# A gating product moved from VectorE to GpSimd in a selective scan

## The diff under test

The product moves to GpSimd. ScalarE adds the one in a second operation (lift), which reads the gate in PSUM and writes the new SBUF buffer s_G. The gate of tile k now waits for the lift of tile k-1 instead of the product, and the lift of tile k waits for the product of tile k-1. On ScalarE the lift of tile k+1 is issued after the gate of tile k+1 and before the copies and the decay that follow. On GpSimd the product of tile k is issued first in step k, then the output of tile k-1, then the source of tile k+1. Before the first lift ScalarE waits for a transfer of the stage before.

```diff
+        s_G = m.take(QUAD * SEG)
...
             def gate(x):
                 until(act, "logsum", x.k + 1)
-                until(act, "inp", x.k)
+                until(act, "lift", x.k)
                 apart(act)
                 nc.scalar.activation(x.body(psG), x.body(s_L[x.L]), ACT.Tanh, scale=0.5,
                                      bias=vec[:, V_LE:V_LE + 1]).then_inc(S["gate"], 1)
+
+            def lift(x):
+                until(act, "gate", x.k + 1)
+                until(act, "inp", x.k)
+                apart(act)
+                nc.scalar.activation(x.body(s_G), x.body(psG), ACT.Identity, bias=1.0).then_inc(S["lift"], 1)
...
             gate(X[0])
             log_tail(X[0])
+            for s in range(2):
+                act.wait_ge(bc_kept[s], 24 * B)
+            lift(X[0])
             for k in range(K_LOOP):
...
                     gate(X[k + 1])
                 if k + 1 < NS:
                     log_tail(X[k + 1])
+                if k + 1 < K_LOOP:
+                    lift(X[k + 1])
                 if k:
                     put(X[k - 1], 0)
...
-            def gated(x):
-                until(dve, "gate", x.k + 1)
-                until(dve, "src", x.k + 1)
-                nc.vector.scalar_tensor_tensor(x.body(s_w[x.w]), x.body(psG), 1.0, x.body(s_w[x.w]), ALU.add,
-                                               ALU.mult).then_inc(S["inp"], 1)
...
             for k in range(K_LOOP):
-                gated(X[k])
                 if k + 1 < K_LOOP:
                     clip(X[k + 1], 16, 32)
...
+            def gated(x):
+
+                until(pool, "lift", x.k + 1)
+                until(pool, "src", x.k + 1)
+                apart(pool)
+                nc.gpsimd.tensor_tensor(x.body(s_w[x.w]), x.body(s_G), x.body(s_w[x.w]), ALU.mult).then_inc(S["inp"], 1)
...
             for k in range(K_LOOP):
-                if k + 1 < K_FIRST:
-                    source(k + 1)
+                gated(X[k])
                 if k:
                     output(X[k - 1])
-                if K_FIRST <= k + 1 < K_LOOP:
+                if k + 1 < K_LOOP:
                     source(k + 1)
```

More of the change, by code:

```diff
@@ L593, in build_program @@
         X_LO, X_HI, X_POS, X_R, X_J, X_JV, X_H, X_T, X_V = range(9)
-        S = {n: sem(f"scan_{n}") for n in ("clip", "src", "out", "logsum", "inp", "state", "decay", "gate", "ltail",
+        S = {n: sem(f"scan_{n}") for n in ("clip", "src", "out", "logsum", "inp", "state", "decay", "gate", "lift", "ltail",
                                            "htail", "wpad", "ysum", "added", "picked")}
@@ L947, in slot @@
                 gate(Y[0])
+                lift(Y[0])
                 for i in range(QUAD):
@@ L952, in slot @@
                         gate(Y[i + 1])
+                        lift(Y[i + 1])
                     if i:
@@ L1126, in slot @@
                 for i in range(QUAD):
-                    gated(Y[i])
                     if i + 1 < QUAD:
@@ L1239, in slot @@
                 for i in range(QUAD):
+                    gated(Y[i])
                     if i + 1 < QUAD:
```

## What the kernel has to compute

```python
dA = jnp.exp(dt[..., None] * A)
dB = dt[..., None] * B_s[:, :, None, :]
def _pscan(a, b):
    s = jnp.exp(jnp.cumsum(jnp.log(jnp.clip(a, 1e-06)), axis=1))
    return s * jnp.cumsum(b / (s + 1e-08), axis=1)
h = _pscan(dA, dB * x_[..., None])
y = jnp.sum(h * C_s[:, :, None, :], axis=-1) + D_skip * x_
```

## Where the time went without the edit

| what | value |
|---|---|
| time, median of 3 runs | 755.98 us (755.65 to 757.01) |
| the profiled execution's own time | 756.35 us |
| its span, first to last instruction | 754.5 us |
| VectorE busy | 474.3 us (63% of the span) |
| ScalarE busy | 334.9 us (44%) |
| GpSimd busy | 314.9 us (42%) |
| TensorE matmuls busy | 518.9 us (69%) |
| chain that ended last, by engine | VectorE 26%, GpSimd 23%, issue 20%, TensorE 18% |

### Profiler output for the unedited kernel

How to read it: one execution, slowest core, us unless ns; L and a number is a source line. 1 busy time by engine, 2 the same in 40 slices (tenths; PEclk the granted TensorE clock), 3 DMA queues, 4 the chain that set the end, 5 groups by cost and what they waited for, 6 DMA issues and landing times.

```text
span 754.5 us, 7950 instructions
## 1 busy us (share of the span) xinstructions
PE 518.9 (69%) x1998; PEld 328.8 (44%) x1999; DVE 474.3 (63%) x1093; ACT 334.9 (44%) x678; POOL 314.9 (42%) x261
## 2 busy tenths in 40 slices
PE   3997787654254437678788886345689787888781
PEld 3765554432132213233355543234466555555561
DVE  0679999998899999997146563456644343333210
ACT  1767777765333324354668875122033232222230
POOL 3000000000565437865043431112358888787875
PEclk9999999886555557999989998555799999999886
DMA  5423432424603034530300000553213333333323
GB/s 172 136 59 93 112 109 80 162 81 118 234 1 111 0 139 136 196 113 0 120 1 0 1 1 0 216 133 97 75 34 48 40 45 43 44 43 44 44 36 28
DMA packets 45952, 59.29 MB, mean 79 GB/s; under 512 B 10294, under 2 KB 38764, under 8 KB 45148
## 3 DMA queue, kind: packets, MB, share of 16 engines
q1 hardware_dynamic: 27808, 40.00, 16.6%
q0 software_dynamic: 12976, 17.99, 12.4%
q10 hardware_dynamic: 5132, 0.89, 0.7%
HBM read 38.25 MB, written 20.47 MB: 78 GB/s over the span
## 4 chain that ended last, share of the span: by engine, by line
DVE 26%; POOL 23%; issue 20%; PE 18%; DMA 6%; ACT 3%; DVEq 1%; SPq 1%; ACTq 0%; POOLq 0%
POOL out L1658 11%; POOL work L1648 5%; DVE work L1014 3%; DVE xs L550 3%; PE psum L227 2%; POOL work L1146 2%; PE psum L1268 2%; PE psum L477 2%; DMA out<-work 2%; DVE xs L1578 2%; DVE work L416 1%; POOL work L1165 1%; PE psum L1697 1%; DVE dt L427 1%; DVE work L402 1%
## 5 line engine op out<-in xcount | busy, mean ns | idle before, releaser
L1658 POOL DMA_INDIRECT out<-xs,work x64 | 100.7, 1574 | 27.3 <-issue 18.6
L1139 POOL TENSOR_TENSOR work<-dtx,work 128x544 f32<-128x544 f32 x16 | 20.3, 1268 | 186.7 <-DMA work<-bc_head 186.7
L1735 ACT ACTIVATE xs<-psum,vec 128x512 f32<-128x512 f32 x64 | 43.9, 687 | 104.2 <-PE psum L1687 102.8
L1635 DVE TENSOR_SCALAR_CACHE_REDUCE work<-psum,work 128x272 f32<-128x272 f32 x64 | 32.0, 501 | 86.7 <-PE psum L1628 86.7
L1648 POOL DMA_INDIRECT work<-x_rows,work x64 | 62.2, 972 | 30.4 <-issue 16.8
L1697 PEld LDWEIGHTS psum<-dt,xs 128*128 128x128 f32 x512 | 69.5, 213 | 3.2 <-issue 0.5
L1697 PE MATMUL psum<-dt,xs 128*128 128x128 f32 x512 | 69.4, 295 | 0.1
L796 PE MATMUL psum<-work,ident 128*128 128x272 f32 x64 | 34.9, 701 | 44.0 <-POOL work L1160 44.0
L871 ACT ACTIVATE psum<-first,vec 128x544 f32<-128x544 f32 (+1 forms) x28 | 24.9, 889 | 80.0 <-DVE first L1000 80.0
L1687 PE MATMUL psum<-work,dt 128*128 128x512 f32 x128 | 59.8, 593 | 0.8 <-DVE work L1638 0.8
L1628 PE MATMUL psum<-work 128*128 128x273 f32 x128 | 41.9, 422 | 11.0 <-DVE work L1618 9.8
(11 more groups left out here) (231 smaller groups left out, 1200.4 us busy)
## 6 DMA issues: line engine op xcount, KB each, us to landing
first<-patches_in SPq DMA_DIRECT2D x16, 432.0 KB, 3.4
dt<-w_in SPq DMA_DIRECT2D x2, 2048.0 KB, 9.6
dt_tab<-dt SPq DMA_DIRECT2D x16, 255.0 KB, 3.5
dt_tab<-dtx SPq DMA_DIRECT2D x16, 255.0 KB, 4.1
work<-bc_tab SPq DMA_DIRECT2D x8, 510.0 KB, 6.7
h_save<-work SPq DMA_DIRECT2D x1, 2176.0 KB, 8.0
work<-bc_head SPq DMA_DIRECT2D x2, 1088.0 KB, 10.4
work<-h_save SPq DMA_DIRECT2D x1, 2176.0 KB, 8.8
```

The lines of the kernel that those rows point to most:

```text
L1658: pool.indirect_dma_start(out, bass.IndirectOffsetOnAxis(ap=idx[:, i:i + 1], axis=0), oute[u % 2][:, j, :], None, compute_op=ALU.add).then ...
L1735: nc.scalar.activation(hid[u % 2][:, f, :], bank[f][:, 0:UNIT], ACT.Gelu, bias=vec[:, V_B1 + u // 2 * FT + f:V_B1 + u // 2 * FT + f + 1]). ...
```

## Timing with the edit

Slower: a run takes 2.2% more time than it did.

The changed kernel takes 771.08 us (770.25 to 776.96, 4 runs) against 756.37 us (755.65 to 757.01, 4 runs) of the kernel before: a ratio of 1.0215, with a 95% interval of 1.0170 to 1.0259. It is slower by about 15 us. Its profiled execution took 771.18 us, with a span of 769.4 us.

A forecast was written before the change was run, and what follows sets the result against it. The prediction took the loop of state scan, decay, clip, log scan, state scan as the bound. Short steps 5.9, long steps 9.6 and gathers 1, less gains of 4.4, made 12 us slower: 768 us, range 761 to 776.

The forecast's parts named there:

- VectorE's product was worth little: Steady scan steps: VectorE's product ran beside ScalarE's decay, so taking it away buys about 0.1 us a step.
- The short steps: Tiles of 544 elements a partition: ScalarE's added operation overruns its 0.27 us idle time, 14 steps of 0.4, 5.9 us slower.
- The long steps and the gathers: Tiles of 1020 elements: added operation costs all of its time, nine steps of 1.07, 9.6 us; GpSimd's gathers 1 us.
- GpSimd's three multiplications: GpSimd's three products a tile take 3.8 and 6.6 us, under the resulting steps of about 4.5 and 8.1 us.
- The steps with the lists: VectorE's live count and slot lists: decay has long ended, so the product's time really goes, about 3 us gained in three steps.
- The start: Start of the scan: the first log scans run ahead, about 1.4 us gained.
- the gains: Scan steps with live count and slot lists, about 3 us, and start of the scan, about 1.4 us: 4.4 us less.
- The rival: ScalarE: the added operation hides in its waits, only the gains stay, about 751.5 us; faster had a chance of 0.07.

## Review

### Why the prediction was right in direction and range, and where its terms were off

**The main cause.** The change costs 15 us mainly because ScalarE's new operation (the lift), which adds the one, is issued between the gate and the decay and delays the decay, and the loop runs through the decay: state scan, decay, clip of the next tile, log scan, state scan. With that operation alone added to the kernel before, and the product left on VectorE, the time went from 756.63 to 769.45 us, and the scan grew by 10.7 of the change's 15.2 us. GpSimd's product alone, without the operation on ScalarE, gave 760.14 us: a smaller second cost, in the steps with gathers and lists and not in a plain step.

**That VectorE's product was worth little.** The prediction said that the product ran beside the decay, so that in a steady step its removal buys about 0.1 us. With the product left out altogether, steps stayed at 4.13 and at 7.00 and 7.12 us, as before, and VectorE stood idle for 0.73 and 1.15 us in its place; the kernel took 753.20 us, 3.4 less than the kernel before beside it. Even the 0.1 us was too much. VectorE had been busy for 56.1 of 58 us in the short tiles, and still it was not what bound the loop.

**The short steps.** Predicted: 14 times 0.4, put at 5.9 us (0.4 as written makes 5.6). Measured: 0.23 in a step, with one step 0.53 longer, 3.64 us in all. The mechanism was right and the term too large: the lift lasts 0.62 us, but the decay could start 0.52 us after the lift's start. And from the start of ScalarE's small copy behind the gate, 0.20 us pass to the lift, where 0.50 us had passed to the decay. From gate to decay it became 1.38 us for 1.16.

**The long steps and the gathers.** Predicted: nine times 1.07 and 1 for the gathers, 10.6 us. Measured: 8.81 us, with 1.00 us in each of five plain steps. The lift of 1.02 us fell whole on the path, because before there was no idle time between the copies and the decay. Two steps behind the last gathers took 1.67 and 1.40 us more than before, one that had been irregular before, 8.91 us, took 8.00, and the last step took 1.66 more: there the state scan, at 368.68 us, waited for the product, which ended at 368.60, past the decay's end at 367.93. So the mechanism held in the plain steps, and the rest came out of irregular steps that the term didn't have. GpSimd's three multiplications took about 3.8 and 6.7 us in a tile, as said (the rows given for it make 3.7 and 6.5).

**The steps with the lists.** Predicted: a gain of about 3 us, since there the decay has long ended. This step failed, and in sign: the stretch became 2.72 us longer. First, the gain had been rated too high: in the kernel before, the decay had long ended in only two of these four steps. In the other two it ended at 263.42 and 287.89 us, just before the clips at 263.45 and 287.92. With the product left out altogether, the two steps became 0.63 and 1.11 us shorter, and the whole stretch 0.91.

Second, VectorE's small operations came to run beside GpSimd's: an addition of one column took 2.10 us for 0.16, a scan over 32 elements 1.11 for 0.22, each ending with the GpSimd operation that had begun before it. With GpSimd's product alone, and no lift, they took 2.09 and 1.08 us as well, so these longer times come with GpSimd's work and not with the lift. The Trainium skill has a rule for it under "SBUF — State Buffer", section "Who interferes with whom": a VectorE instruction with two SBUF inputs takes its second one through a read interface that it shares with GpSimd, and the shared ports are an exclusive lock. The trace agrees: both small operations have two SBUF inputs. The state scan, whose other input is in PSUM, keeps its 2.26 us at 355.55 us, though a GpSimd source of 2.17 us had begun at 354.17.

Third, the lift delays the decay here too, and with it the copies and TensorE's count behind them: VectorE stood idle for 2.04 us before a clip, where with GpSimd's product alone and no lift it was 1.18, and for 1.92 us before the count, where it was 0.78. GpSimd's product alone made the stretch 0.57 us longer and the lift alone 0.45, so most of the 2.72 us came only with both.

**The start.** Predicted: 1.4 us gained, because the log scans run ahead. Measured: 0.17. VectorE's second clip has to wait for the first decay, which came behind ScalarE's table load, gate and lift: VectorE was idle for 3.57 us before it, until the decay.

**The sum.** 12 us were forecast and about 15 measured, 768 and 771 us, inside the range of 761 to 776. The sum was nearer than its terms, and that is luck: the steady steps and gathers were put 4 us too high (16.5 for 12.45), and the gains, 4.4 us, did not come and turned into a loss of 2.5, so two errors of opposite sign partly cancelled.

**The rival.** The prediction's way to a faster kernel was that the lift hides in ScalarE's waits. It hides partly in short steps, and not at all in long ones. With the lift issued behind the decay, plain steps did return to 4.15 and 7.02 to 7.20 us, but the kernel still took 766.62 us: in the steps with GpSimd's gathers, up to 10.14 us, the state scan then waited for the product, which this kernel issues behind gathers and output.

### What to carry to other kernels

An engine that looks full in the slices can still be waiting in turn with another: see what each of its operations starts on, and if an operation runs beside the one that the next has to wait for, moving it away is worth only the small rest. When work is moved, look first at what the move adds on the engine whose result is in the loop, and at which place in its order; 1 us of ScalarE ahead of the decay cost 1 us a step, 1.2 us of VectorE beside it had cost nothing. An operation moved to GpSimd can also lengthen small VectorE operations with two SBUF inputs that start while GpSimd is busy, and it gets behind the gathers that GpSimd issues. The trace before can show the first: there a VectorE operation of one column already took 2.12 us, until GpSimd's source ended.

### What the runs showed of the hardware

GpSimd's product of two SBUF tiles took 1.33 us for 544 elements a partition and 2.34 us for 1020, where VectorE's took 0.70 and 1.19 us with one input in PSUM. A VectorE addition over 128x1 elements took 2.10 us when a GpSimd multiplication over 1020 elements was running and 0.16 us without. Two SBUF inputs weren't needed for this in every case: with GpSimd's product alone, a VectorE TENSOR_SCALAR over 32 elements with one SBUF input took 0.67 us for 0.18, and ended at 257.02 us, with GpSimd's product at 256.98. Consecutive ScalarE operations without a wait between them start closer than their durations: the decay started 0.52 us after a lift of 0.62 us.
